# Reordering the attention stage of a fused convolution and attention kernel, with two row-sum accumulators and moved band constants

## The diff under test

- The band constants of the third layer are made behind the inputs of the second layer instead of ahead of the last block statistics of the first.
- In the relu of the first layer, the maximum with zero and the addition to x become one instruction for each half.
- Keys are filled first, then the first queries, half of the values, the first differences, the other half of the values, and the second queries. ScalarE takes the first queries; VectorE takes the residual earlier and the second queries later. The values and the picked residual swap PSUM banks.
- In each look, the score matmuls are written before the differences.
- The first block's negated maxima are made by GpSimd; the reduction becomes one maximum of two.
- Even and odd pairs of exponentials are summed into two accumulators, and the totals take 32 matmuls instead of 16.
- The join and division of the first query block come later; the join of the second comes ahead of its totals.

```diff
-                band_constants()
...
             l1_inputs()
+            band_constants()
             l1_stats()
...
                 for h in range(QBLK):
                     here = slice(BLK * h, BLK * h + BLK)
-
                     for r in (2, 3):
...
-                    step(last)
-                    for r in (2, 3):
-                        last = v.tensor_scalar(relu_out[QUARTER[r], here], relu_out[QUARTER[r], here], 0.0, None, ALU.max)
-                    step(last)
+                step(last)
+                for h in range(QBLK):
+                    here = slice(BLK * h, BLK * h + BLK)
                     v.wait_ge(bn_out, 2 * (h + 1))
-                    v.tensor_tensor(x_own[:, here], x_own[:, here], relu_out[:, here], ALU.add).then_inc(relu_added, 1)
+                    v.scalar_tensor_tensor(x_own[:, here], relu_out[:, here], 0.0, x_own[:, here], ALU.max, ALU.add)\
+                        .then_inc(relu_added, 1)
...
-    KEY_BANKS, QUERY_BANKS, VALUE_BANKS, SUM_BANKS, PICK_BANKS = (0, 2), (1, 3), (4, 5), (6, 7), (6, 7)
+    KEY_BANKS, QUERY_BANKS, VALUE_BANKS, SUM_BANKS, PICK_BANKS = (0, 2), (1, 3), (6, 7), (6, 7), (4, 5)
...
+        def negated_maxima(eng, j):
...
+            nm_step(eng.tensor_scalar(neg_max[:, 2, :], neg_max[:, j, :], -1.0, None, ALU.mult))
+            nm_step(eng.tensor_copy(nm_parts[:, :, :, 0], all_rows(2)))
+            nm_step(eng.tensor_tensor(neg_max[:, 3, :], neg_max[:, 2, :], nm_parts[:, :, 0, 0], ALU.subtract))
+            nm_step(eng.tensor_copy(nm_parts[:, :, :, 1], all_rows(3)))
+            eng.tensor_tensor(nm_parts[:, :, :, 2], all_rows(3), nm_parts[:, :, :, 1], ALU.subtract).then_inc(nm_ready, 1)
...
+            pool.wait_ge(maxima_known, 1)
+            negated_maxima(pool, 0)
...
+                v.tensor_tensor(neg_max[:, j, :], maxes[:, j, :, 0], maxes[:, j, :, 1], ALU.max).then_inc(maxima_known, 1)
+                if j:
+                    v.wait_ge(maxima_known, 2)
+                    v.wait_ge(nm_mm, 1)
+                    negated_maxima(v, 1)
...
-                if i == 0:
-                    v.tensor_copy(prob_sums[:, j, :], probs[:, p % 4, :]).then_inc(prob_summed, 1)
+                sums = prob_sums[j][:, p % 2, :]
+                if i < 2:
+                    v.tensor_copy(sums, probs[:, p % 4, :]).then_inc(prob_summed, 1)
                 else:
-                    v.wait_ge(prob_summed, p)
-                    v.tensor_tensor(prob_sums[:, j, :], prob_sums[:, j, :], probs[:, p % 4, :], ALU.add).then_inc(prob_summed, 1)
+                    v.wait_ge(prob_summed, p - 1)
+                    v.tensor_tensor(sums, sums, probs[:, p % 4, :], ALU.add).then_inc(prob_summed, 1)
...
@@ VectorE, attention @@
                 l3_normed()
-                take_queries(0)
+                take_residual()
                 key_differences()
-                take_queries(1)
-                take_residual()
+                take_second_queries()
                 for k in range(PAIRS):
                     largest(k)
-                    if k == 2 * SUBQ - 1:
+                    if k == 2 * SUBQ:
                         negated(0)
...
-                    if p == 2 * ROUNDS + 5:
+                    if p == 2 * ROUNDS + 9:
                         divide_sums(0)
...
@@ ScalarE @@
                 take_keys(h)
+            take_first_queries()
+            read_values(0)
             differences_above_zero(0)
-            for k in range(2):
-                read_values(k)
+            read_values(1)
...
@@ TensorE, attention @@
                     fill_keys(h)
-                    fill_queries(h)
-                for u in range(2 * SUBQ):
+                fill_queries(0)
+                for u in range(SUBQ):
                     fill_values(u)
-                for n in range(PAIRS + 1):
+                look_for_maxima(0)
+                for u in range(SUBQ, 2 * SUBQ):
+                    fill_values(u)
+                fill_queries(1)
+                for n in range(1, PAIRS + 1):
                     look_for_maxima(n)
...
-                    if g == ROUNDS + 2:
+                    if g == ROUNDS + 3:
                         join_values(0)
                 weigh(ROUNDS * QBLOCKS - 1)
+                join_values(1)
                 total(1)
-                join_values(1)
```

More of the change, by code:

```diff
@@ L75 @@
 PAIRS = 2 * LOOKS
-NM_STEPS = 5
+NM_STEPS = 4
 def build(nc, x, x_packed, off_w, off_b, conv_w, gamma, beta, l1_w, l1_ax, l1_aw, off2_w, off2_b, conv2_w, conv2_b,
@@ L147, in build @@
         at += 4 * 2 * BLK
-        prob_sums = flat_quads[:, at:at + 4 * BLK].rearrange("p (j n) -> p j n", j=2)
+        prob_sums = [sums.rearrange("p (k n) -> p k n", k=2) for sums in (flat_quads[:, at:at + 4 * BLK], arena[:, QLEN:QLEN + 4 * BLK])]
         att_values = scratch[:, 0:BLK]
@@ L211, in build @@
         maxes = sb("maxes", [P, QBLOCKS, SUBQ, 2])
-        neg_max = sb("neg_max", [P, 3, SUBQ])
+        neg_max = sb("neg_max", [P, 4, SUBQ])
         nm_parts = sb("nm_parts", [P, SUBQ, 4, C], BF16)
@@ L302, in build @@
         weights_spread = sem("weights_spread")
-        filled = sem("bank_filled"); keys_ready = sem("keys_ready"); queries_ready = sem("queries_ready")
+        filled = sem("bank_filled"); keys_ready = sem("keys_ready"); queries_ready = sem("queries_ready"); second_queries_ready = sem("second_queries_ready")
         values_filled = sem("values_filled"); values_read = sem("values_read")
@@ L306, in build @@
         diffs_ready = sem("key_differences_ready"); maxed = sem("maxed"); nm_steps = sem("nm_steps")
-        nm_ready = sem("nm_ready"); nm_mm = sem("nm_mm"); nm_rows = sem("nm_rows")
+        nm_ready = sem("nm_ready"); maxima_known = sem("maxima_known"); nm_mm = sem("nm_mm"); nm_rows = sem("nm_rows")
         scored = sem("scores_ready"); probs_ready = sem("probs_ready"); summed = sem("values_summed"); prob_summed = sem("probs_summed")
@@ L386, in build, with nm_step, all_rows @@
         QUADS_ON_SCALAR = ((0, 2), (1, 2), (1, 3), (2, 2), (3, 2), (3, 3))
+        def negated_maxima(eng, j):
+            at = [NM_STEPS * j]
+            def nm_step(ins):
+                at[0] += 1
+                ins.then_inc(nm_steps, 1)
+                eng.wait_ge(nm_steps, at[0])
+            def all_rows(k):
+                return neg_max[:, k, :, None].to_broadcast([P, SUBQ, 4])
+            nm_step(eng.tensor_scalar(neg_max[:, 2, :], neg_max[:, j, :], -1.0, None, ALU.mult))
[3 more added lines that the diff above has]
+            eng.tensor_tensor(nm_parts[:, :, :, 2], all_rows(3), nm_parts[:, :, :, 1], ALU.subtract).then_inc(nm_ready, 1)
         @block.sync
@@ L1152, in l3_normed, with take_second_queries @@
                 step(v.tensor_tensor(value_bias[:, 1:2], value_bias[:, 0:1], norm[own, NORM_3, 1:2], ALU.add))
[L1154 to L1159, removed]
+            def take_second_queries():
+                v.wait_ge(filled, 4)
+                v.tensor_scalar(queries[:, BLK:2 * BLK], psum[:, QUERY_BANKS[1], :], score_bias[:, 0:1], None, ALU.add)\
+                    .then_inc(second_queries_ready, 1)
             def key_differences():
@@ L1511, in take_keys, with take_first_queries @@
             def take_keys(h):
-                act.wait_ge(filled, 2 * h + 1)
+                act.wait_ge(filled, h + 1)
                 act.activation(keys[:, BLK * h:BLK * (h + 1)], psum[:, KEY_BANKS[h], :], ACT.Identity, bias=score_bias[:, 1:2])\
                     .then_inc(keys_ready, 1)
+            def take_first_queries():
+                act.wait_ge(filled, 3)
+                act.activation(queries[:, 0:BLK], psum[:, QUERY_BANKS[0], :], ACT.Identity, bias=score_bias[:, 0:1])\
+                    .then_inc(queries_ready, 1)
             def read_values(k):
@@ L1936, in look_for_maxima @@
                     pe.wait_ge(keys_ready, QBLK)
-                    pe.wait_ge(queries_ready, QBLOCKS)
+                    pe.wait_ge(residual_ready, QBLOCKS)
+                    pe.wait_ge(second_queries_ready, 1)
+                if n == 2:
                     pe.wait_ge(values_read, 2)
-                if n == 2:
-                    pe.wait_ge(residual_ready, QBLOCKS)
                 if n < PAIRS:
@@ L1946, in look_for_maxima @@
                 for i in range(2):
+                    if n:
+                        r = 2 * (1 - e) + i
+                        scores = pe.matmul(psum[:, LOOK_BANKS[1 - e].start + i, :], queries[QUARTER[r], P * ((n - 1) // 2):P * ((n - 1) // 2 + 1)],
+                                           keys[QUARTER[r], BLK:2 * BLK], start=True, stop=True)
+                if n:
+                    scores.then_inc(looked, 1)
+                for i in range(2):
                     if n < PAIRS:
@@ L1950, in look_for_maxima @@
                                                 key_diffs[QUARTER[r], :], start=True, stop=True)
[L1951 to L1954, removed]
                 if n < PAIRS:
```

(12 more changed lines are left out.)

## What the kernel has to compute

```python
x = x + _L0_conv_ref(_gn(x), ...)   # deformable 3x3 convolution, batch norm, relu
x = x + _L1_conv_ref(_gn(x), ...)   # two 1x1 products with sign and tanh
x = x + _L2_conv_ref(_gn(x), ...)   # deformable 3x3 convolution
x = x + _L3_conv_ref(_gn(x), ...)   # attention
```

```python
f1 = einsum('oc,bcn->bon', w1, xf) + b1      # queries
f2 = einsum('oc,bcn->bon', w2, xf) + b2      # keys
f3 = einsum('oc,bcn->bon', w3, xf) + b3      # values
A = softmax(einsum('bcn,bcm->bnm', f1, f2), axis=-1)
out = einsum('bcm,bnm->bcn', f3, A) + xf
```

## Baseline

| | us |
|---|---|
| median of 3 runs (lowest, highest) | 551.96 (551.47, 553.49) |
| the profiled execution, its own time | 553.38 |
| its span on the slowest core | 551.5 |
| spans of the 8 cores | 543.5 to 551.5 |
| TensorE matmuls busy | 463.0 (84%) |
| VectorE busy | 444.9 (81%) |
| ScalarE busy | 362.5 (66%) |
| GpSimd busy | 49.7 (9%) |

### Its profile

The page is one execution under the profiler, slowest core; times in us unless marked ns, Lnnn a source line. Parts: engine busy times, 40 slices in busy tenths (PEclk is TensorE's granted clock), DMA queues, the critical chain, the costliest instruction groups (busy, mean ns, idle before and its releaser), DMA issues. The chain is left out here.

```text
span 551.5 us, 10073 instructions; the slowest of 8 cores (543.5 to 551.5 us)
## 1 busy us (share of the span) xinstructions
PE 463.0 (84%) x3914; PEld 286.0 (52%) x3914; DVE 444.9 (81%) x599; ACT 362.5 (66%) x487; POOL 49.7 (9%) x116
## 2 busy tenths in 40 slices
PE   0793689999999999536679799999999996779993
PEld 0253568888888888413335455555555553223220
DVE  5935289999999999887569688788888886698995
ACT  2854666667666766345568678888888853667761
POOL 7967200000000000200000000000000000000000
PEclk9998699999999999856879999999999999899997
DMA  4213975674665760000411000000000000000000
GB/s 85 59 41 78 117 155 101 109 143 92 123 137 96 133 124 4 2 0 1 99 47 28 3 1 1 4 1 1 1 2 2 2 1 3 0 1 2 1 6 8
DMA packets 26812, 25.04 MB, mean 45 GB/s; under 512 B 5220, under 2 KB 25476, under 8 KB 26628
## 3 DMA queue, kind: packets, MB, share of 16 engines
q1 hardware_dynamic: 26756, 24.31, 22.8%
HBM read 20.74 MB, written 1.18 MB: 40 GB/s over the span
## 5 line engine op out<-in xcount | busy, mean ns | idle before, releaser
L750 DVE TENSOR_TENSOR and_products_or_weighted<-psum,tile_data 128x768 f32<-128x768 f32 x96 | 86.5, 949 | 16.7 <-PE psum L1660 14.1
L1833 PE MATMUL psum<-hat_x_odd_or_band_images,e_rows_or_l_or_quad_rows 64*128 64x192 f32 x768 | 91.0, 358 | 2.7 <-DVE tile_data L1068 1.9
L1660 PE MATMUL psum<-e_rows_or_l_or_quad_rows 128*128 128x256 f32 x288 | 67.6, 391 | 16.0 <-ACT e_rows_or_l_or_quad_rows L1327 13.3
L1833 PEld LDWEIGHTS psum<-hat_x_odd_or_band_images,e_rows_or_l_or_quad_rows 64*128 64x128 f32 x768 | 62.8, 192 | 29.5 <-issue 24.6
L1068 DVE TENSOR_TENSOR tile_data<-psum,quads 128x768 f32<-128x768 f32 x64 | 60.8, 953 | 19.6 <-PE psum L1833 19.5
L1660 PE MATMUL psum<-e_rows_or_l_or_quad_rows,hat_x_odd_or_band_images 128*128 128x256 f32 x288 | 69.1, 386 | 0.0
L1660 PEld LDWEIGHTS psum<-e_rows_or_l_or_quad_rows 128*128 128x128 f32 x288 | 55.3, 197 | 23.7 <-issue 13.5
L1458 ACT ACTIVATE quads<-psum,minus_band_rows 128x768 f32<-128x768 f32 x64 | 54.1, 897 | 19.2 <-PE psum L1795 19.2
L1660 PEld LDWEIGHTS psum<-e_rows_or_l_or_quad_rows,hat_x_odd_or_band_images 128*128 128x128 f32 x288 | 52.3, 190 | 9.3 <-issue 3.0
L1848 PE MATMUL psum<-tile_data,conv_rep 128*32 128x256 f32 x576 | 46.0, 394 | 4.5 <-DVE tile_data L1068 2.8
L758 DVE TENSOR_TENSOR and_products_or_weighted<-and_products_or_weighted 128x1152 f32<-128x1152 f32 x32 | 43.5, 1358 | 1.1
(11 more groups left out here) (234 smaller groups left out, 734.3 us busy)
## 6 DMA issues: line engine op xcount, KB each, us to landing
products_or_attention<-positions SPq DMA_DIRECT2D x30, 576.0 KB, 8.6
products_or_attention<-positions SPq DMA_DIRECT2D x4, 288.0 KB, 15.9
x_of_both_or_own_quarter<-in_x SPq DMA_DIRECT2D x4, 256.0 KB, 4.9
positions<-scratch SPq DMA_DIRECT2D x4, 256.0 KB, 3.2
products_or_attention<-products_or_attention SPq DMA_DIRECT2D x21, 32.0 KB, 1.8
e_rows_or_l_or_quad_rows<-e_rows_or_l_or_quad_rows SPq DMA_DIRECT2D x4, 132.0 KB
x_own_packed<-in_x_packed SPq DMA_DIRECT2D x1, 512.0 KB, 5.8
e_rows_or_l_or_quad_rows<-e_rows_or_l_or_quad_rows SPq DMA_DIRECT2D x4, 104.0 KB
```

The source lines that it names most:

```text
L750: v.tensor_tensor(out4, mixed, weights_of_pairs[:, n, 3 * ky:3 * ky + 3, :, :].rearrange("p k j b -> p k (j b)") [:, :, :, None].to_broadc ...
L1660: last = pe.matmul(MIX[ky][:, PAIR_TAP * kx:PAIR_TAP * (kx + 1)], hat_x[n % 2][:, 3 * ky + kx, :], img_t[:, 2 * n + ky:2 * n + ky + ROWS4, ...
L1833: last = pe.matmul(psum[:, 2 * m + side, UNIT // 4 * u:UNIT // 4 * (u + 1)], windows[mine, u, C * row:C * (row + 4)], hats[mine, u, :, :], ...
```

## Forecast, written ahead of the run

The prediction took one serial chain as the bound, through VectorE around the first normalisation and in most of attention, TensorE close behind. 1.6 + 1.2 + 1.4 + 3.6 + 1.0 = 8.8 us turned 551.96 into 543.2 us, between 539.5 and 547.5.

## On the chip

Run time went down by 1.5%.

The changed kernel takes 0.985 of the time of the kernel before, with a 95% interval from 0.9825 to 0.9875. The three runs compared are 542.55, 543.51 and 545.75 us, against a median of 551.96 us before. Two further runs, in which the cores of one die showed a lower granted clock, are left out. The gain is 8.3 us by the ratio, 7.6 us by the two profiled executions (553.38 to 545.75 us). The forecast was 543.2 us.

The account below looks back on a forecast made before the run.

Parts of the forecast that it names:

- the end: End of attention: VectorE's 2.07 us wait for the join goes, but sixteen further matmuls enter the totals; 1.0 us gained.
- The constants and the relu: First normalisation: moving constants into idle VectorE time gains 1.6 of 1.9 us; joining maximum and addition gains 1.2 of 1.7.
- The start of attention: Start of attention: filling and reading values behind the first differences removes most of TensorE's 2.19 us idle time; 1.4 us gained.
- The negation on GpSimd: Maxima in attention: counted as nothing, since the matmuls for the next maxima follow at their own pace.
- Two accumulators: Softmax: VectorE drops below TensorE, which sets the pace; 0.12 us for each of 30 additions, 3.6 us gained.
- The way to the other side: Softmax: TensorE gaps halve its clock for about five rounds, adding 12 us, ending at 555 us; chance of slower 0.04.

## Review

### Why the prediction was right in its total and wrong in several of its steps

The main cause of the measured 8.3 us is time taken off the single chain ahead of the softmax, in two places, of 2.9 and 3.7 us. Around the first normalisation, the moved constants and the joined maximum gave 1.48 and 1.40 us; run alone they shortened the same two stretches from 3.29 to 1.48 us and from 8.15 to 6.76 us, and the kernel took 0.9889 of the time before. At the front of attention, the new filling order run alone took the way to the first maximum from 11.69 to 9.73 us and the sixteen looks for the maxima from 22.69 to 22.30 us. Putting the first block's negated maxima back from GpSimd to VectorE lengthened the looks by 1.11 us, and writing the differences ahead of the scores again by 0.41 us; together these two parts account for the step from 22.30 to 20.99 us. The softmax and the end, where the prediction placed more than half of its gain, gave 0.6 us: 49.3 us before, 48.7 us after. Even these are uncertain by some 0.4 us, as the old softmax took 49.1 and 49.7 us in the two runs that left it alone.

**The constants and the relu, 1.6 and 1.2 us: right, with a cost left out.** They measured 1.48 and 1.40 us. Both were on the chain, and the limits that the prediction named were the ones met: the last block's arrival and ScalarE's own halves. But the stretch to which the constants moved was not idle enough. In the second layer they ended 10.05 us after the first statistics of the packed x on every core, where the first half of x was ready at 8.75 to 9.66 us on seven of the eight; on these seven the stage then took 13.76 us. A core whose x was complete at 10.08 us took 13.76 us with the moved constants, and 13.19 us with the new fills alone, where the constants stand at their old place.

**The start of attention, 1.4 us: 2.0 us, half of it by luck.** The prediction counted on less waiting for the reading of the values. TensorE's idle time ahead of the second look did fall from 2.19 to 0.94 us, but the look began only 1.01 us sooner (8.39 instead of 9.40 us after the normalised input). The other 1.0 us was not foreseen. In the kernel before, the granted clock was 0.50 from the second look to the first maximum on seven of eight cores, and this took 2.29 us (0.56 and 2.08 us on the eighth); in the changed kernel it was 1.00 and took 1.29 us on all eight. The fills bring it: with them alone the clock was 1.00 and the time 1.35 us, with the constants and the relu alone 0.50 and 2.29 us. It reaches into the looks as well: before, they took 23.3 us on the three cores with a granted clock of 0.92 there and 22.5 us on the four with 0.99, and with the fills alone 22.30 us on every core at 1.00.

**The negation on GpSimd, counted as nothing: wrong.** The prediction took it that the matmuls set the pace of the maxima, whatever VectorE does. VectorE's read frees the bank that TensorE fills for the look after next, so VectorE is part of the pace. With the negation put back, the looks took 22.10 instead of 20.99 us. GpSimd took 0.20 to 0.27 us for a step, off the chain.

**Two accumulators, 3.6 us: the step that failed.** The prediction read that an addition cost 1.32 us and a pair of key tiles 1.20 us on TensorE, and counted the difference thirty times. The additions did quicken, to 1.17 us. But TensorE paced the exponentials already: first to last took 41.24 us before and 41.23 us after. The quicker additions could gain only what VectorE lagged behind, and the last addition ended 3.4 us after the last exponential before and 3.05 us after. By the rows that lag stayed because the first block's division (some 1.8 us of VectorE) now comes six additions before the end: VectorE waited 0.92 us for ScalarE shortly before it, so it had caught up, and after it 1.15 us per addition leaves next to nothing to catch up with against 1.20 us. No run moved the division alone.

**Where the rest went: the totals.** Twice as many matmuls took 2.43 instead of 0.67 us, at the change of query block and again at the end, 1.8 us each. The first time they replaced a wait of 1.61 us that the later join had removed, so the exponentials gained nothing. The second time they stood against the early join, which saved 1.96 us: the end gained 0.2 us where 1.0 us was forecast. With the same matmuls in another order a total took 1.08 us and the stage from the first copy to the end 46.0 instead of 48.7 us. With one running sum and short totals it took 47.8 us. So as written, the two accumulators cost 0.9 us against one; with turned totals they brought 1.8 us (one sum with turned totals was not run).

That the sum of 8.8 us came close to the measured 8.3 us is luck, because its errors made up for each other: 4.0 us were missed in the softmax and at the end (0.6 instead of 4.6 us), and 2.3 us came unforeseen from the looks (1.7 instead of nothing) and the start of attention (2.0 instead of 1.4). Another 0.44 us show in the second layer (14.20 to 13.76 us); they are not shown to be a gain of the change, as the stage took 13.65 us with the fills alone, which leave it as it was. The stages sum to 7.45 us, so some 0.9 us of the timed 8.3 us lie within the scatter of the runs. The way to the other side that the prediction named, TensorE's clock halving in the softmax, did not happen: the granted clock was 1.00 from the first exponential to the last on all eight cores in both traces. With the fills alone it did fall there on two of eight cores (to 0.57 over 4 us), and from first to last their exponentials took 43.26 instead of 41.60 us.

### What to carry to other kernels

Before counting a faster engine's gain once per iteration, find what paces the iteration: only the lag of the slower engine at the end can come back. Price what a change adds by its order too: here the same 32 small matmul instructions took 2.43 us with four steps in a row on the same part of the output, and 1.08 us with neighbours on different parts. Idle time of an engine inside a loop of two engines that free each other's buffers is not slack: work put there moved the whole loop, here by 1.11 us. When a gap of TensorE is closed, read the granted clock of the stretch behind it as well: here it was worth as much as the gap.

### What the hardware showed that was not expected

**Order of small matmuls.** 32 matmul instructions of 128x128 with 32 output rows took 2.43 us with four accumulating steps in a row on one quarter of the output partitions, and 1.08 us with the quarters in turn; 16 of them, two in a row on one quarter, took 0.67 us. The Trainium skill, TensorEngine Tiling (Array Packing), section Tiling Modes, says that tiles operate independently and that different tiles can run their matmuls in parallel. The trace agrees: with neighbours in different quarters the same instructions took less than half the time. The Trainium skill, TensorE: Matmul & The Clock Gate, section Part 3: Packing small matmuls, says that matmuls keep their program order; by that rule a second step on the same quarter would also hold back the other quarters behind it. The 2.43 us fit this, but no run here tests it by itself.

**A wait on one's own predecessor.** Additions of 128x1024 that wait for the one just before began 1.33 us apart, and 1.14 us apart where they wait only for the one before that and ScalarE does not hold them up; the instruction itself is 1.22 us long in both. The Trainium skill, VectorE: DVE Perf Modes, section The DRAIN you can't avoid, tells of eight copies that took 13.88 us with a semaphore after each and with one after the last alone. Here the two differ by 0.19 us per operation, and for this case the measurement decides.

**TensorE's clock behind a gap.** At the start of attention the engine was busy for 1.13 of the 3.32 us ahead of the second look in the kernel before, and the granted clock behind that was 0.50; in the changed kernel it was busy for 3.08 of 4.01 us and the clock stayed at 1.00. From the start of the second look to the first maximum it took 2.30 us at the lower level and 1.29 us at the full one.

**A stage held by moved work.** In the second layer the granted clock over the stage was 0.61 to 0.72 on the cores before and 0.62 to 0.87 after, and the same four matmul instructions took 3.75 us on the slowest core before, at 0.50, and 1.96 us on the slowest core after, where the clock had risen to 1.00 by then. The stage took 13.2 to 14.9 us on the cores before, and 13.76 us on seven of eight after, whether their clock was 0.71 or 0.87: there the moved constants, not TensorE, end last. So a faster clock brought nothing beyond 13.76 us.
